# Edge lists by folded rows: keys in fp32, clamped edges extracted inside the exchange, scan parts behind the histogram

## The chip, the cores and the metric

One core of one Trainium2 chip. The metric is device microseconds of one execution of the program. Engines: TensorE (PE), VectorE (DVE), ScalarE (ACT), GpSimd (POOL); SyncE (SP) issues most of the plain transfers.

## What is computed

One graph block, in two layers. The first mixes a pair representation `x` (128 x 32 tokens of 64 features) with a protein pair table (128 x 128 x 64) and a compound pair table (32 x 32 x 64), all layer-normed:

```
ab1, ab2 = sigmoid(lin(z_norm)) * lin(z_norm)          # gated projections, 32 channels each
block1 = einsum('bikc,bkjc->bijc', protein_processed, ab1)
block2 = einsum('bikc,bjkc->bijc', ab2, compound_processed)
x = x + sigmoid(lin(z_norm)) * lin(ln(block1 + block2))
```

The second is a graph attention over 4096 nodes and 262144 random edges `(src, dst)`, drawn from 0 to 16383, then four experts of which two are used:

```
h = x @ W_gat;  e = leaky_relu(a_src[src] + a_dst[dst])
alpha = softmax of e over the edges of each dst;  agg = segment_sum(h[src] * alpha, dst)
scores = mean over heads of layernorm(agg);  w = softmax(top2(scores))
x = x + sum over experts of w_e * (gelu(x W1_e + b1_e) W2_e + b2_e)
```

Indices from 4096 on are outside the 4096 nodes: a `src` is clamped to 4095, an edge with such a `dst` is dropped. So there are two kinds of edges: plain ones (about one in sixteen) with both ends inside, whose rows must be gathered one by one, and clamped ones (`src` at least 4095), of which only the number per `dst` matters.

## The kernel before

All loops are unrolled and every engine runs its own list in the written order; semaphores join them. Each partition p holds 2048 of the edges and later owns the 32 nodes 32p to 32p+31.

*Keys.* VectorE makes `dst * 4096 + src + 1` for plain edges and 0 for others into `work` (L1057 to L1063). `compact` (L1067) takes the largest 24 of each of 16 chunks of 128 columns with `MAX8` (eight largest of a row) and `MATCH_REPLACE8` (writes 0 over them), which gives `cand1`, 384 columns. ScalarE counts the keys and prepares the clamped keys, and GpSimd multiplies them together (`clamped_keys`, L495).

*Norms.* `total`, `center`, `square`, `total_sq`, `divide` norm 172 tiles in groups; `rstd` (L1165) releases the last divisions on GpSimd. TensorE projects 16 banks of x, 4 of compound, 16 of protein; ScalarE takes the sigmoid of each and `read_bank` on VectorE multiplies.

*Exchange.* `merge` (L1167) sorts `cand1` down to the 176 largest in 22 rounds, with twelve banks read between rounds. From them eight bf16 features per key are made (L1182 to L1208); they go to DRAM and come back turned (L414 to L416). In 64 *shows* TensorE multiplies them with `owner_w` so that each partition sees, for each of the 128 rows, the keys that it owns as large values; VectorE takes the top eight of each (L1302) into `coll`. The same loop holds the last eight protein banks, the block products (`blocks`, L859), the channel norm, four updates of x, and the token norm.

*Behind the shows.* `compact` over `coll` (L1330), `node_row_parts` (the 24 numbers of each node, stored to DRAM as `node_rows`), and a second `merge` into `recv`. After its first four rounds of eight, indices are ready, and GpSimd gathers one slot (128 rows) per indirect DMA, 160 of them (L545), in parts `PARTS` 0 to 112, 112 to 152, 152 to 176. Each part is scanned (`scan_part`, L1423) and stored; 32 indirect DMAs then fetch the last slot of each node (the tails, L561).

*Clamped edges.* `compact(clamped, ...)` gives 768 columns `ccand`, its first round while the features travel, the other five after the second merge, with the reductions `dslot` between them. They are counted in six blocks: VectorE compares two digits with all values (`onehots`, L1413), TensorE multiplies (64 matmuls per block, L961), which gives a histogram. Order on VectorE: block 0, scan part 0, block 1, scan parts 1 and 2, blocks 2 to 5. Then the final softmax terms, expert gates and the output (from L1605).

## Time and profile before

| | |
|---|---|
| median of 3 runs | 568.33 us (565.03 to 568.66) |
| profiled execution | 573.71 us, span 571.6 us |
| busy: PE, DVE, ACT, POOL | 281.4, 432.9, 153.4, 288.0 us |
| mean granted TensorE clock | 0.659 |

All times in the text are from the start of the span of the profiled execution. A window shows how long each engine was busy in a stretch; PEclk is the granted clock of TensorE, 1.00 being 2.4 GHz and 0.50 being 1.2 GHz. In the chain, each piece is what released the next one. In a timeline, the bracket says how long the engine was idle before the instruction and what ended that.

### The profile page before, as it was taken

How to read it: one execution, taken by the hardware profiler on the slowest of the kernel's cores; microseconds unless marked ns; L12 is line 12 of the kernel's file. 1: busy time of each engine (PE TensorE's matmuls, PEld its weight loads, DVE VectorE, ACT ScalarE, POOL GpSimd, SP SyncE). 2: the span in 40 equal slices, each digit the busy share in tenths (PEclk: the TensorE clock that was granted, in tenths of full speed). 3: DMA queues.
4: the chain of work that ended last, by engine and by line, in shares of the span. 5: the costliest groups of instructions: out<-in, count | busy, mean ns of one | idle time of the engine just before them, and what ended most of it. 6: DMA issues, size and time to landing. Idle time of an engine off the chain costs nothing.

```text
span 571.6 us, 4407 instructions
## 1 busy us (share of the span) xinstructions
PE 281.4 (49%) x1195; PEld 166.6 (29%) x1195; DVE 432.9 (76%) x1112; ACT 153.4 (27%) x304; POOL 288.0 (50%) x289
## 2 busy tenths in 40 slices
PE   0002988918968268605767206502800299993000
PEld 0001334706835062201212104302500177772000
DVE  5999668997797999999999993096018945604997
ACT  0652562412210114409999700000000000001100
POOL 9975649700010000777777777677773577000082
PEclk9999995968976556956576655555555555555555
DMA  8970000010000000011110111103111111000001
GB/s 251 202 122 1 0 1 1 0 43 10 1 2 0 0 2 28 10 10 10 11 11 10 10 10 11 10 7 105 10 10 40 28 10 11 2 0 2 0 0 73
DMA packets 28701, 15.20 MB, mean 27 GB/s; under 512 B 24020, under 2 KB 27172, under 8 KB 28164
## 3 DMA queue, kind: packets, MB, share of 16 engines
q1 hardware_dynamic: 20836, 11.96, 8.4%
q0 software_dynamic: 6608, 2.82, 5.7%
q10 hardware_dynamic: 1232, 0.13, 0.3%
q8 instruction: 10, 0.16, 0.1%
q14 instruction: 15, 0.12, 0.1%
HBM read 10.93 MB, written 3.96 MB: 26 GB/s over the span
## 4 chain that ended last, share of the span: by engine, by line
DVE 32%; POOL 28%; PE 24%; issue 11%; DMA 3%; ACT 1%; POOLq 0%; DVEq 0%; SPq 0%
POOL stage_c L545 27%; PE bank L961 11%; DVE cand L1073 3%; PE bank L809 3%; DVE stage_c L1302 2%; DVE xin L1704 2%; DVE stage_b L1700 2%; DVE cand L1173 2%; PE bank L828 2%; DMA stage_c<-in_L_ffn_edge_index 2%; DVE stage_a L1418 2%; DVE stage_c L1083 1%; DVE xn L1083 1%; PE bank L795 1%; PE bank L896 1%
## 5 line engine op out<-in xcount | busy, mean ns | idle before, releaser
L545 POOL DMA_INDIRECT stage_c<-node_rows,senti x160 | 156.0, 975 | 115.3 <-DVE senti L1339 65.2
L961 PE MATMUL bank<-stage_a 128*128 128x128 bf16 x384 | 97.5, 435 | 97.3 <-DVE stage_a L1418 97.3
L961 PEld LDWEIGHTS bank<-stage_a 128*128 128x128 bf16 x384 | 67.8, 178 | 126.9 <-DVE stage_a L1418 98.7
L1418 DVE TENSOR_TENSOR stage_a<-bank,bdc 128x8192 bf16<-128x8192 bf16 x12 | 52.4, 4418 | 15.2 <-PE bank L961 15.1
L737 ACT ACTIVATE stage_a<-stage_a,rows 128x176 f32<-128x176 bf16 x128 | 43.9, 461 | 20.6 <-DVE stage_a L1363 20.6
L936 PE MATMUL bank<-xnT,w1s 64*128 64x512 f32 x64 | 25.6, 888 | 41.1 <-ACT hid L717 34.6
L1433 DVE TENSOR_TENSOR stage_c<-stage_c,dslot 128x448 f32<-128x448 f32 (+2 forms) x3 | 2.2, 735 | 53.9 <-DMA stage_c<-node_rows,senti 53.9
L561 POOL DMA_INDIRECT stage_c<-slot_rows,taili x32 | 30.2, 944 | 21.8 <-DMA slot_rows<-stage_c 12.4
L1302 DVE MAX8 stage_c<-bank 128x8 f32<-128x176 f32 x128 | 34.9, 332 | 6.9 <-PE bank L896 6.6
L1394 DVE TENSOR_REDUCE dslot<-stage_a 128x176 f32<-128x5632 f32 x4 | 38.8, 9702 | 0.0
L593 POOL TENSOR_TENSOR stage_b<-stage_b,stage_c 128x704 f32<-128x704 f32 x4 | 7.4, 1868 | 57.4 <-DVE stage_c L1693 57.4
L896 PE MATMUL bank<-stage_c,owner_w 128*128 128x176 bf16 x128 | 20.6, 273 | 28.1 <-DVE stage_c L1302 14.2
L746 ACT ACTIVATE stage_c<-stage_c 128x448 f32<-128x448 f32 (+2 forms) x6 | 2.1, 390 | 112.7 <-DVE stage_c L1448 112.7
L535 POOL CAST bdc<-count_i 128x2048 bf16<-128x2048 int32 x1 | 1.9, 1893 | 50.6 <-PE bank L865 50.6
L772 ACT ACTIVATE stage_c<-stage_c 128x384 f32<-128x384 f32 x1 | 0.5, 522 | 85.7 <-DVE stage_c L1611 85.7
L517 POOL TENSOR_TENSOR stage_a<-stage_a,stats 128x1024 f32<-128x1024 f32 (+1 forms) x11 | 19.7, 1824 | 7.0 <-DVE stats L1165 5.7
L809 PE MATMUL bank<-bdz,tT 128*128 128x384 f32 x32 | 21.1, 753 | 0.0
L896 PEld LDWEIGHTS bank<-stage_c,owner_w 128*128 128x128 bf16 x128 | 10.6, 110 | 36.0 <-DVE stage_c L1302 21.2
L784 PE MATMUL bank<-ident,w_nat 128*128 128x128 f32 x1 | 0.4, 447 | 41.7 <-DMA mask<-in_L_conv_z_mask 41.7
L1083 DVE MATCH_REPLACE8 stage_c<-stats,stage_c 128x128 f32<-128x128 f32 x80 | 21.0, 282 | 0.0
L936 PEld LDWEIGHTS bank<-xnT,w1s 64*128 64x128 f32 x64 | 6.4, 246 | 47.6 <-ACT hid L717 38.1
L828 PE MATMUL bank<-bdp,tT 128*128 128x128 f32 x128 | 19.4, 297 | 0.0
(331 smaller groups left out, 700.8 us busy)
## 6 DMA issues: line engine op xcount, KB each, us to landing
stage_a<-in_L_conv_protein_pair SPq DMA_DIRECT2D x8, 512.0 KB, 7.8
stage_c<-node_rows,senti POOLq DMA_INDIRECT x160, 2.4
stage_c<-in_L_ffn_edge_index SPq DMA_DIRECT2D x2, 1024.0 KB, 7.0
slot_rows<-stage_c SPq DMA_DIRECT2D x1, 1344.0 KB, 4.7
xin<-in_x SPq DMA_DIRECT2D x1, 1024.0 KB, 12.7
out<-xin SPq DMA_DIRECT2D x2, 352.0 KB, 2.7
stage_c<-slot_rows,taili POOLq DMA_INDIRECT x32, 2.4
slot_rows<-stage_c SPq DMA_DIRECT2D x1, 480.0 KB, 2.5
```

What stands on the lines that cost most here:

```text
L545: g.indirect_dma_start(out=gath[:, l, :], out_offset=None, in_=node_rows[:, :], in_offset=bass.IndirectOffsetOnAxis(ap=locali[:, 2, l:l + ...
L561: g.indirect_dma_start(out=agg_in[:, j, :], out_offset=None, in_=slot_rows[:, :], in_offset=bass.IndirectOffsetOnAxis(ap=taili[:, j:j + 1] ...
L737: ins = a_.activation(segd[:, h % 2, j, :], seg[:, j, :], ACT.Copy, scale=rows[:, j, HF + HEADS + h:HF + HEADS + h + 1])
L809: p_.matmul(ps[:, 0:6 * E], tT[:, b, m, :], bdz[:, :, :].rearrange("p a b -> p (a b)"), start=False, stop=True, skip_group_check=True).the ...
L828: mm = p_.matmul(ps[:, 2 * E * m:2 * E * (m + 1)], tT[:, b, m, :], bdp[:, :, :].rearrange("p a b -> p (a b)"), start=False, stop=True, ski ...
L896: mm = p_.matmul(ps, owner_w[:, row % RPT, :], keys, start=True, stop=True, skip_group_check=True)
L936: mm = p_.matmul(bank[q][:, :], w1s[E * q:E * (q + 1), e, :], xnT[E * q:E * (q + 1), 4 * b:4 * b + 4, :].rearrange("p t n -> p (t n)"), st ...
L961: mm = p_.matmul(pair_ps, high[:, :, c], low[:, :, c], start=(b == 0 and c == 0), stop=(b == OHB - 1 and c == PAIRS - 1))
L1083: v.match_replace(part, dest[:, take * c + 8 * r:take * c + 8 * r + 8], part, 0.0) \
L1302: v.max(coll[:, 8 * k:8 * k + 8], bank[4 + m % 2][:, SLOTS * r:SLOTS * (r + 1)]) \
L1394: v.tensor_reduce(dslot[:, h], segd[:, h % 2].rearrange("p j l -> p l j"), AX.X, ALU.add) \
L1418: ins = v.tensor_tensor(onehot[:, b % 2, h].rearrange("p k (a c) -> p k a c", c=REP), every_k.to_broadcast([P, 64, OHC // REP, REP]), coun ...
```

## The change

Keys are made as `(4096 - dst) * 4096 - src`, positive for a `dst` inside, in two VectorE passes, the first of which waits for a ScalarE pass (`src_less`). The row of 2048 is then *folded*: maximum and minimum of its halves, and again of the maxima, to 1024, 512, 256 and 128. The 128 last maxima are kept whole; of the four arrays of minima the largest 16, 24, 32 and 40 are taken by `sweep_keys`. That is a list of 240 (`LIST`), which needs no first merge: it is made into features right behind the weights, with 240 columns. All 16 protein banks move into the shows, and the compound banks are read before them. `left`, the clamped keys, is made on VectorE; `clamped_rest` folds it and extracts 640 columns inside the show loop at show 31. The GpSimd products and one ScalarE count are gone. `coll` is reduced by columns (its first two of eight whole, the third and fourth by three rounds, the rest by one), so that the second merge reads 288 columns. `node_row_parts` stands behind its ninth round. The histogram has five blocks; scan part 0 stands before the last one, scan parts 1 and 2 behind the histogram and `own_scores`. On SP's queue the sources come before the targets and 13 parameter loads before the pair tables. Places of other steps in the show loop (`AT_...`) are moved to fit. `make_features` is the old code at 240 columns, with a clamp at 0 ahead and keys turned by `16777216 - key`.

```diff
-CH1, TAKE1 = 128, 24
-NCH1 = EC // CH1
-W1 = NCH1 * TAKE1
+FOLDS = (1024, 512, 256, 128)
+TAKES = (16, 24, 32, 40)
+LIST = FOLDS[-1] + sum(TAKES)
 SLOTS = 176
-CH2, TAKE2 = 128, 40
 Y2 = P * 8
-NCH2 = Y2 // CH2
-W2 = NCH2 * TAKE2
+TAKE23, TAKE4 = 24, 8
+W2 = 2 * P + TAKE23 + TAKE4
+EMPTY = float(NODES * NODES)
 RPG = 2
 FEATS = 8
 RPT = P // FEATS
 PENALTY = 2.0 ** 17
-CH3, TAKE3 = 128, 48
-NCH3 = EC // CH3
-W3 = NCH3 * TAKE3
+KEPT3 = 512 + 24 + 8 + 24 + 16 + 8
+W3 = 640
...
-SCAN_BEFORE = (1, 2, 2)
+SCAN_BEFORE = 4
...
+    AT_CLAMPED = 31
+    AT_TURN_AB, AT_BLOCKS, AT_SUM, AT_CENTER, AT_SUMSQ, AT_SCALE, AT_TURN_NB = 33, 34, 43, 45, 47, 49, 50
...
+    left = clamped
+    hp1, hq1 = work[:, 0:1024], work[:, 1024:2048]
+    hp2, hq2, hr, fs = (left[:, 512 * n:512 * (n + 1)] for n in range(4))
+    hx, fy = work[:, 0:512], work[:, 512:1024]
+    hq3, hx1, fx2 = (work[:, 1024 + 256 * n:1280 + 256 * n] for n in range(3))
+    hm, hn = left[:, 0:256], left[:, 256:512]
+    hb, hz, fw, fc = (left[:, 512 + 128 * n:640 + 128 * n] for n in range(4))
+    CLAMPED_TAKES = ((fc, 24), (fw, 8), (fx2, 24), (fy, 16), (fs, 8))
...
+        sp.dma_start(esrc, edges[0].rearrange("(p c) -> p c", p=P)).then_inc(src_in, 16)
         sp.dma_start(edst, edges[1].rearrange("(p c) -> p c", p=P)).then_inc(edges_in, 16)
-        sp.dma_start(esrc, edges[0].rearrange("(p c) -> p c", p=P)).then_inc(edges_in, 16)
         sp.dma_start(xin[:, :, :], x.rearrange("a i j e -> (a i) j e")).then_inc(x_in, 16)
 
+        for dst, src in loads[len(loads) // 2 + 3:]:
+            sp.dma_start(dst, src, allow_slow_non_contiguous=True).then_inc(params_in, 16)
...
+        act.wait_ge(limits_set, 3)
+        act.wait_ge(src_in, 16)
+        a_.activation(src_less, esrc, ACT.Identity, bias=limits[:, 0:1]).then_inc(src_shifted, 1)
+        act.wait_ge(edges_in, 16)
+        a_.activation(dst_left, edst, ACT.Relu, bias=limits[:, 1:2], scale=-1.0).then_inc(act_, t.up())
         act.wait_ge(act_, t.n)
-        a_.activation(clamped, clamped, ACT.Relu)
-        a_.activation(dst_ok, dst_ok, ACT.Relu).then_inc(clamped_parts, 1)
+        a_.activation(yscratch, dst_left, ACT.Sign, accum_out=counts[:, 0:1]).then_inc(clamped_parts, 1)
...
+                ps, keys = bank[4 + m % 2][:, LIST * r:LIST * (r + 1)], turned_feats[:, row // RPT, :]
...
+        dve.wait_ge(src_shifted, 1)
+        dve.wait_ge(edges_in, 16)
+        v.scalar_tensor_tensor(ktmp, edst, -float(NODES), src_less, ALU.mult, ALU.subtract).then_inc(vec, t.up())
+        settle()
+        v.scalar_tensor_tensor(work, esrc, float(LAST), ktmp, ALU.is_lt, ALU.mult).then_inc(vec, t.up())
+        settle()
+
+        for n, width in enumerate(FOLDS):
+            source = work if n == 0 else larger_of[n - 1]
+            larger = larger_of[n] if width > FOLDS[-1] else cand1[:, 0:width]
+            a, b = source[:, 0:width], source[:, width:2 * width]
+            v.tensor_tensor(larger, a, b, ALU.max).then_inc(vec, t.up())
+            v.tensor_tensor(smaller_of[n], a, b, ALU.min).then_inc(*((keys_folded, 1) if n == 0 else (vec, t.up())))
+            settle()
+        dve.wait_ge(clamped_parts, 1)
+        v.scalar_tensor_tensor(left, esrc, float(LAST), dst_left, ALU.is_ge, ALU.mult).then_inc(vec, t.up())
...
+        def sweep_keys(r, replace):
+
+            taken = FOLDS[-1]
+            for n, (take, width) in enumerate(zip(TAKES, FOLDS)):
+                if r < take // 8:
+                    top = cand1[:, taken + 8 * r:taken + 8 * r + 8]
+                    if not replace:
+                        v.max(top, smaller_of[n]).then_inc(vec, t.up())
+                    elif r < take // 8 - 1:
+                        v.match_replace(smaller_of[n], top, smaller_of[n], NONE).then_inc(vec, t.up())
+                taken += take
+            settle()
...
+        sweep_keys(0, False)
+        sweep_keys(0, True)
         total_sq(0)
         total_sq(1)
+        sweep_keys(1, False)
         dve.wait_ge(std_x, 1)
         v.reciprocal(xr[:, 1], xr[:, 0]).then_inc(vec, t.up())
         settle()
         v.scalar_tensor_tensor(xr[:, 2], tssq[:, 0:XT], 1.0 / E, xr[:, 1], ALU.mult, ALU.mult).then_inc(vec, t.up())
         settle()
         v.tensor_tensor(xr[:, 2], xr[:, 2], xr[:, 1], ALU.mult).then_inc(var2_x, 1)
+        sweep_keys(1, True)
         dve.wait_ge(std2_x, 1)
         v.reciprocal(xr[:, 3], xr[:, 3]).then_inc(vec, t.up())
         settle()
         v.tensor_tensor(trstd[:, 0:XT], xr[:, 1], xr[:, 3], ALU.mult).then_inc(rstd, 1)
+        sweep_keys(2, False)
+        sweep_keys(2, True)
+        sweep_keys(3, False)
+        sweep_keys(3, True)
+        sweep_keys(4, False)
...
+        make_features()
...
+        for n in range(NX, EARLY):
+            read_bank(n)
...
-        merge(cand1, sent, lambda r: read_bank(NX + read_after.index(r)) if r in read_after else None)
...
-        compact(clamped, ccand, CH3, NCH3, TAKE3, rounds=range(1))
...
+        def clamped_rest():
+
+            def halves(ap):
+                return ap[:, 0:ap.shape[1] // 2], ap[:, ap.shape[1] // 2:]
+
+            def split(larger, smaller, a, b):
+                v.tensor_tensor(larger, a, b, ALU.max).then_inc(vec, t.up())
+                v.tensor_tensor(smaller, a, b, ALU.min).then_inc(vec, t.up())
+
+            dve.wait_ge(normed, len(groups))
+            split(hp1, hq1, *halves(left))
+            settle()
+            split(hp2, hq2, *halves(hp1))
+            split(hr, fs, *halves(hq1))
+            settle()
+            split(ccand[:, 0:256], hq3, *halves(hp2))
+            split(hx, fy, hq2, hr)
+            settle()
+            split(hx1, fx2, *halves(hx))
+            v.memset(ccand[:, KEPT3:W3], 0.0).then_inc(vec, t.up())
+            settle()
+            split(hm, hn, hq3, hx1)
+            settle()
+            split(ccand[:, 256:384], hb, *halves(hm))
+            split(hz, fw, *halves(hn))
+            settle()
+            split(ccand[:, 384:512], fc, hb, hz)
+            settle()
+            for r in range(3):
+                taken = 512
+                for source, take in CLAMPED_TAKES:
+                    if r < take // 8:
+                        v.max(ccand[:, taken + 8 * r:taken + 8 * r + 8], source).then_inc(vec, t.up())
+                    taken += take
+                settle()
+                taken = 512
+                for source, take in CLAMPED_TAKES:
+                    if r < take // 8 - 1:
+                        v.match_replace(source, ccand[:, taken + 8 * r:taken + 8 * r + 8], source, NONE).then_inc(vec, t.up())
+                    taken += take
+                settle()
...
+            elif m == AT_CLAMPED:
+                clamped_rest()
...
-        compact(coll, cand2[:, :], CH2, NCH2, TAKE2, between=between_rounds)
+        token_scale()
+
+        by_place = coll.rearrange("p (k c) -> p c k", c=8)
+        spare_places = rows[:, :, :].rearrange("p j r -> p (j r)")
+        third, rest = spare_places[:, 0:2 * P], spare_places[:, 2 * P:6 * P]
+        v.tensor_copy(third.rearrange("p (c k) -> p c k", c=2), by_place[:, 2:4, :]).then_inc(vec, t.up())
+        v.tensor_copy(rest.rearrange("p (c k) -> p c k", c=4), by_place[:, 4:8, :]).then_inc(vec, t.up())
+        settle()
+        for r in range(TAKE23 // 8):
+            v.max(cand2[:, 2 * P + 8 * r:2 * P + 8 * r + 8], third).then_inc(vec, t.up())
+            if r == 0:
+                v.tensor_copy(cand2[:, 0:2 * P].rearrange("p (c k) -> p c k", c=2), by_place[:, 0:2, :]).then_inc(vec, t.up())
+                v.max(cand2[:, 2 * P + TAKE23:W2], rest).then_inc(vec, t.up())
+            settle()
+            if r < TAKE23 // 8 - 1:
+                v.match_replace(third, cand2[:, 2 * P + 8 * r:2 * P + 8 * r + 8], third, 0.0).then_inc(vec, t.up())
+                settle()
...
+            elif r == AT_ROWS:
+                node_row_parts()
...
-        compact(clamped, ccand, CH3, NCH3, TAKE3, between=between_sweeps, rounds=range(1, TAKE3 // 8))
-        v.tensor_scalar(cidx, ccand, -1.0, None, ALU.add).then_inc(vec, t.up())
+        v.tensor_scalar(cidx, ccand, -1.0, float(NODES), ALU.mult, ALU.add).then_inc(vec, t.up())
...
+        for h in range(HEADS):
+            dve.wait_ge(weighted, h + 1)
+            v.tensor_reduce(dslot[:, h], segd[:, h % 2].rearrange("p j l -> p l j"), AX.X, ALU.add).then_inc(dslot_done, 1)
...
+            if b == SCAN_BEFORE:
+                scan_part(0)
             onehots(b)
...
+        for n in range(1, len(PARTS) - 1):
+            scan_part(n)
```

## Rows read from the trace of the kernel before

**Rows 1.** the page, chain of work that ended last, shares by line
```profile
POOL stage_c L545 27%; PE bank L961 11%; DVE cand L1073 3%; PE bank L809 3%; DVE stage_c L1302 2%; DVE xin L1704 2%; DVE stage_b L1700 2%; DVE cand L1173 2%; PE bank L828 2%; DMA stage_c<-in_L_ffn_edge_index 2%; DVE stage_a L1418 2%; DVE stage_c L1083 1%; DVE xn L1083 1%; PE bank L795 1%; PE bank L896 1%
```

**Rows 2.** timeline of GpSimd: start, us, line, operation, count, idle before it
```profile
228.88 1.09 POOL L545 DMA_INDIRECT stage_c<-node_rows,senti  x1 [65.18 <-DVE senti L1339]
...
486.04 0.94 POOL L561 DMA_INDIRECT stage_c<-slot_rows,taili  x1 [0.30 <-issue]
```

**Rows 3.** the page, DMA issues: last number is median us to landing
```profile
stage_c<-slot_rows,taili POOLq DMA_INDIRECT x32, 2.4
```

**Rows 4.** chain from 440 us on: start, us, what
```profile
453.78 64.78 PE bank L961 x256
```

**Rows 5.** windows: busy us (count) per engine, PEclk, DMA share, GB/s
```profile
489.50:524.50 35.00, 30.50 (x122) 21.47 (x120) 9.04 (x19) 0.00 (x0) 0.00 (x0) 0.50 0.00 0
```

**Rows 6.** windows of the front, columns as in rows 5
```profile
18.42:43.13 24.71, 0.85 (x3) 0.47 (x3) 23.80 (x122) 15.85 (x13) 19.65 (x17) 1.00 0.98 161
43.13:52.53 9.40, 3.06 (x12) 1.74 (x12) 8.93 (x25) 1.36 (x2) 3.77 (x2) 1.00 0.00 2
52.53:86.50 33.97, 27.44 (x56) 9.88 (x56) 24.41 (x37) 19.02 (x32) 18.51 (x18) 0.99 0.00 0
86.50:118.50 32.00, 26.78 (x152) 18.66 (x152) 29.10 (x77) 12.41 (x24) 24.21 (x12) 0.80 0.00 1
118.50:123.29 4.79, 0.00 (x0) 0.00 (x0) 4.46 (x23) 0.00 (x0) 0.00 (x0) 0.63 0.00 0
130.70:199.52 68.82, 50.41 (x338) 36.51 (x337) 56.06 (x160) 13.92 (x24) 2.25 (x2) 0.77 0.00 1
199.52:228.88 29.36, 21.62 (x78) 12.82 (x80) 28.84 (x130) 9.53 (x15) 0.00 (x0) 0.56 0.04 15
```

**Rows 7.** timeline of ScalarE, its start
```profile
15.22 1.28 ACT L637 ACT_TABLE_LOAD   x1 [15.22 <-issue]
...
23.26 2.00 ACT L641 ACTIVATE stage_b<-stage_c,limits 128x2048 f32<-128x2048 int32 x1 [2.81 <-POOL per_dst L491]
```

**Rows 8.** groups by shape, VectorE, 20 to 50 us: busy us, mean ns
```profile
L1073 DVE MAX8 cand<-xn 128x8 f32<-128x128 f32 x48 | 9.5, 269 | 0.0
```

**Rows 9.** groups by shape, VectorE, 52 to 130 us
```profile
L1170 DVE MAX8 sent<-cand 128x8 f32<-128x384 f32 x22 | 12.0, 547 | 0.3
```

**Rows 10.** chain, 20 to 36 us
```profile
23.76 4.17 DVE xn L1083 x16
```

**Rows 11.** chain, 95 to 101 us
```profile
98.38 1.46 PE bank L818 x8
```

**Rows 12.** windows of one line: L828 (protein banks), then L865 (blocks)
```profile
134.12:147.40 13.28, 6.95 (x49) 5.81 (x49) 1.00 0.00 0
...
150.41:161.37 10.96, 7.87 (x64) 7.79 (x64) 1.00 0.01 2
```

**Rows 13.** windows of the shows, columns as in rows 5
```profile
129.70:133.30 3.60, 3.58 (x15) 2.87 (x16) 1.70 (x10) 0.38 (x1) 0.00 (x0) 0.50 0.00 0
133.30:150.00 16.70, 15.76 (x125) 12.60 (x123) 13.01 (x43) 7.08 (x15) 0.00 (x0) 1.00 0.01 1
```

**Rows 14.** timeline of VectorE in the shows
```profile
161.57 1.61 DVE L1302 MAX8 stage_c<-bank 128x8 f32<-128x176 f32 x6 [0.29 <-PE bank L896]
```

**Rows 15.** timeline of ScalarE, first and last of its weighting
```profile
256.79 4.09 ACT L737 ACTIVATE stage_a<-stage_a,rows 128x176 f32<-128x176 bf16 x12 [20.58 <-DVE stage_a L1363]
...
318.72 2.78 ACT L737 ACTIVATE stage_a<-stage_a,rows 128x176 f32<-128x176 bf16 x8
```

**Rows 16.** timeline of VectorE: end of second merge, start of second scan part
```profile
247.90 0.56 DVE L1170 MAX8 recv<-cand 128x8 f32<-128x384 f32 x1
...
426.79 0.55 DVE L1433 TENSOR_TENSOR stage_c<-stage_c,dslot 128x160 f32<-128x160 f32 x1 [30.99 <-DMA stage_c<-node_rows,senti]
```

**Rows 17.** the page, costliest groups: count, busy us, mean ns, idle before
```profile
L1418 DVE TENSOR_TENSOR stage_a<-bank,bdc 128x8192 bf16<-128x8192 bf16 x12 | 52.4, 4418 | 15.2 <-PE bank L961 15.1
...
L1394 DVE TENSOR_REDUCE dslot<-stage_a 128x176 f32<-128x5632 f32 x4 | 38.8, 9702 | 0.0
```

194 lines of the change are left out of this document (64 added, 130 removed).

## The prediction

> **What bounds the kernel now.** I read the chain of work that ended last first, then cut the span at its turning points and read the stretches one by one. The largest piece of the chain is GpSimd's row of indirect gathers [rows 1]. So the kernel is a front that ends when the first gather starts, then a GpSimd row of fixed length, then an end. The gathers start at 228.9 and the 32 tail gathers behind them end their issue at 487.0 [rows 2]; with 2.4 us to land [rows 3] the tails are there at 489.4. In the kernel of before they are not the last thing wanted: VectorE comes to them only at 524.5, because the last 64.8 us of histogram matmuls run until 518.6 [rows 4, 5]. These 35 us are what the new order of VectorE's work is after; the front is what the folds and merges are after.
>
> **The first stretches** [rows 6]. Before, the keys are ready at 18.4, they are swept until 43.1, weights prepared until 52.5, and then `total(2)` opens the stretch of layer norms, which ends in `rstd` at 86.5.
>
> *Keys.* VectorE now waits for `src_less` of ScalarE. ScalarE has 19 parameter loads and a table load in front of it, until 16.5, and its pass over 2048 elements takes 2.0 us [rows 7]: VectorE starts at 18.5, when before it had finished all four passes. Two passes remain, 2.3 each by the slope of the next paragraph: 23.2.
> *Folds.* A `MAX8` takes 269 ns at 128 columns and 547 at 384, so 1.09 ns per column; in a row of independent ones each costs 0.20 us (9.5 us for 48) [rows 8, 9]. I price elementwise fp32 work and `MAX8` alike: 0.20, 0.34, 0.62, 1.18 us at 128, 256, 512, 1024. Eight fold instructions: 2 x 2.34, with waits 5.1. `left` is one more pass, 2.3: 30.6.
> *Sweeps.* Old: 48 `MAX8` and 32 replacements, 9.5 + 32 x 0.26 = 17.9. A replacement with its value load is 0.26 (4.17 for 16) [rows 10]. New: 2, 3, 4, 5 `MAX8` at 1024, 512, 256, 128 are 6.6; 1, 2, 3, 4 replacements (0.07 more each) are 4.9; nine waits near 0.1 make 12.4. The other 6.8 us of the old stretch lose some 0.8 of waiting, which sweeps now cover. So 30.6 + 12.4 + 6.0 = 49.0, against 43.1.
> *Weights.* The stretch took 9.4 us with 3.8 us of GpSimd's division in it, and VectorE's small operations there are slow; the division now falls beside sweeps, which had 19.7 us of GpSimd work beside them without harm [rows 6]. Bounds of the saving 0 and 3.8; I take 3, nearer the full overlap: 55.4.
> *Features.* 4.8 us before at 176 columns [rows 6]; 240 columns and one operation more, between 5.2 and 6.5, I take 5.9: 61.3. Nothing hides them now.
>
> So the norms start 8.8 us later. Nothing in that lockstep of VectorE, ScalarE, TensorE and GpSimd changes, and its 34.0 us stay: `rstd` at 95.3. The protein loads move behind 13 parameter loads on SP's queue, perhaps 8 us later, and are wanted only from 61 on: nothing. GpSimd's two products over 2048 elements go from work that nobody waited for: nothing; had they held up the division, their absence would already be in the weights.
>
> **The exchange.** Old: first merge 32.0, features 4.8, their trip through DRAM 7.4 [rows 6]. The merge goes and the trip is over long before. In its place the four compound banks must be projected and read before the first show: the last of them left TensorE at 99.8, 13.3 after `rstd` [rows 11]; with its sigmoid and the next transposes 14.4: first show at 109.7. The saving is 44.2 - 14.4 = 29.8.
>
> The shows pay most of it back. (a) All 16 protein banks now sit in them, one per two shows. Six banks of four pairs went through in 13.28 us at the full clock, 2.21 each, TensorE-bound (15.8 us busy of 16.7) [rows 12, 13]. Four matmuls of 240 instead of 176 columns add 64 x 4 / 2.4 GHz = 0.11; 16 x 2.3 less the transposes missing at the end is 36. (b) `clamped_rest` stands at show 31 on VectorE with nothing beside it: splits of 2x1024, 6x512, 6x256, 6x128 at the prices above are 9.3, ten top-8s and five replacements 5.7, waits 1.4: 16.4. TensorE's shows and transposes are queued behind `keys_taken`, and everything later on VectorE. (c) The second half, old: from the last block at 161.4 to 199.5, 38.1 us, of which 32 shows of two `MAX8` from PSUM. Six of them took 1.61, 0.27 each [rows 14], so 17.2, leaving 20.9 for channel and token work with its waits. With 64 columns more each costs 0.07 more: 0.68 per show. 24 shows of 0.68 are 16.3; the eight under blocks are TensorE's: eight blocks took 10.96 with two shows each [rows 12], with one 9.7. Sum 16.3 + 9.7 + 20.9 = 46.9, and 2 for a cold restart (below): 49. Shows end at 109.7 + 36 + 16.4 + 49 = 211, against 199.5.
>
> *The clock.* In the old trace TensorE had nothing to do from 118.5 on [rows 6]; it restarted at a granted clock of 0.50, that is 1.2 GHz, for 3.6 us, and then ran at 2.4 [rows 13], hence the 2 us; the bounds are 0 and the whole of the eight blocks at half speed, about 10. The Trainium skill, page "TensorE: Matmul & The Clock Gate", section "HAM oscillation — how this bites in real kernels", says that idle gaps put the clock back to its low level and that each burst after them starts cold; the trace agrees at 129.7. By it the 16 us hole would cost a cold restart as I charged, and more if the short bursts after it count as gaps too.
>
> **Behind the shows.** Old 29.4. The compaction of `coll` goes: 40 `MAX8` and 32 replacements, 16.3. Columns come: two strided copies 0.9, three rounds over 256, one copy, one top-8 over 512, together 4.4. Merge rounds are 288 wide, not 384: 0.2 less, five of them, 1.0. But `rows` is now made after the ninth merge round, and GpSimd waits for `rows_stored` before its first gather: four rounds more of 1.05, and a store that used to be hidden, 2.4 by the nearest transfer [rows 3]. 29.4 - 16.3 + 4.4 - 1.0 + 4.2 + 2.4 = 23.1. The first gather starts at 234, about 5.4 later than before.
>
> **Gathers and the end.** From first gather to last tail 258.1 us of GpSimd, with two VectorE scans in it, unchanged. VectorE's late work must stay inside. Weighting took from 256.8 to 321.5, 27.9 to 92.6 after the first gather [rows 2, 15]; its start moves with the second merge, which ended 19.6 behind the first gather [rows 16] and now ends about 11 behind it (it starts 7 after the shows, and 22 rounds of 1.05 with `rows` between are 26.7): `seg` is there near +19, the fourth weighting ends at +84, the last reduction of 9.7 at +94, the first pair of comparisons of 4.4 each at +103 [rows 17]. Five blocks of 16.2 follow (64.8 / 4), with one gap of 2: +186. The second scan part starts when 152 gathers have landed, at 426.8 before, +197.9 [rows 16]. The histogram fits with 11 us to spare, so the 35.0 us [rows 5] shrink to about 1.8 for the branch behind the tails: -33.2. The 47.1 us after 524.5 stay.
>
> Span: 571.6 + 5.4 - 33.2 = 543.8. The profiled execution took 573.7 against a span of 571.6, so 545.9 like for like; it lies 5.4 above the median of 568.33, and as much of that may have been TensorE's histogram, which leaves the chain, I carry half over: **543 us**, 4.5% faster.
>
> **Rivals.**
> 1. *The histogram still ends the chain.* For: 11 us is a thin cover under estimates of late stages. Against: the block time is steady. If the last block ends at +205, the second scan starts 8 to 10 late and the tails with it: 552. From +198 on it decides.
> 2. *The clock stays low after the hole at show 31,* because TensorE then works in short bursts only. For: 0.77 is the mean over the old shows with dips [rows 6]. Against: after the old hole full speed came in 3.6 us. Blocks +7, projections of the last layer +3: 553. The Trainium skill's page "TensorE: Matmul & The Clock Gate" (section "HAM oscillation — how this bites in real kernels") points this way.
> 3. *Slower than before: the protein half runs at 1.2 GHz throughout.* Then each bank costs about 4.3, not 2.3: 16 x 2.0 = 32 more, and 575. It needs more than 25 us lost in the front; against it the same mix ran full from 133.3 to 150 [rows 13].
> 4. *The change does not free the end:* a general path or a wait that keeps tails behind all else. With 33 us not won, 576. The new order has no such wait that I find.
> 5. *Front shorter than I think:* `MAX8` over 240 PSUM columns less dear and restarts free: 533.
>
> **Chances.** Forecast 538 to 549: 0.52; rival 1 0.12, rival 2 0.14, rival 3 0.04, rival 4 0.05, rival 5 0.13. Range 532 to 557. Within 1% is about what this measurement can tell from no change: 562.7 to 574. Faster by over 1% 0.88, within 0.06, slower 0.06.
>
> **What would show it.** Right: `ktmp` near 18.5, `rstd` near 95, last `MAX8` of the shows near 211, first gather near 234, histogram end before the second scan part, and a chain with GpSimd's gathers and tails and no long L961 piece. Wrong: a first gather before 225 or after 245, idle GpSimd between scan and tails, or show periods of 4 us.

## The result, and the profile after

| | us, median | lowest to highest | runs |
|---|---|---|---|
| before | 570.2 | 565.03 to 578.93 | 10 |
| changed | 37469.63 | 37463.35 to 37484.38 | 10 |

The changed kernel takes 65.9 times as long (95% interval 65.70 to 66.02). Every kernel here, changed or not, has executions that are slower than its fastest by 1.5% or more; medians and ranges below are of all executions, but ratios, and differences between the times of two kernels, leave those out. Nothing in the forecast's sum is near that; what decided is a branch that I had left at one line in a rival. First lines from the profile of the changed kernel: its span, the chain that ended last by engine and by line (it answers to [rows 1]), and two groups (count, busy us, mean ns, idle before).

```profile
span 37466.0 us, 188175 instructions
...
DMA 28%; DVE 22%; issue 20%; PE 15%; POOL 11%; DVEq 2%; ACT 1%; POOLq 1%; SPq 0%; ACTq 0%
DMA stage_a<-state_rows,stage_a 16%; DMA state_rows<-stage_a 12%; PE bank L988 11%; POOL stage_a L577 10%; DVE stage_a L1619 4%; DVE stage_a L1626 4%; PE bank L992 3%; DVE stage_a L1624 2%; ACT stage_a L761 1%; DVE stage_a L1650 1%; DVE stage_a L1640 1%; DVE stage_a L1609 1%; DVE stage_a L1612 1%; DVE stage_a L1628 1%; DVE stage_a L1604 1%
...
L988 PE MATMUL bank<-ident,stage_a 128*128 128x128 f32 x16384 | 4251.4, 441 | 12102.2 <-DVE stage_a L1612 12102.2
...
L577 POOL DMA_INDIRECT stage_a<-node_rows,stage_a x4096 | 3922.6, 958 | 7595.6 <-DVE stage_a L1606 6903.0
```

The gathers and the histogram are gone from the chain. In their place stand lines that [rows 1] doesn't have at all: 2048 steps with indirect DMAs from and to `state_rows` and `node_rows` (two a step are the L577 group) and eight TensorE matmuls at L988 each. These are the body of the *general path*, a loop over all 2048 columns of the edge list that takes 128 edges a step. It is entered when `flag` is set, and `flag` is set when the edges counted by kind and the edges kept in the two lists differ by more than 0.5 (L1537). Two timelines (start, us, what, idle before), of GpSimd first and then of VectorE, show where it begins.

```profile
248.85 1.09 POOL L544 DMA_INDIRECT stage_c<-node_rows,senti  x1 [60.45 <-DMA node_rows<-rows]
```

```profile
511.23 0.59 DVE L1571 MEMSET stage_c<- 128x640 f32 x1 [44.63 <-issue]
...
527.73 0.15 DVE L1594 COPY stage_a<-stage_a 128x1 f32 x1 [0.24 <-DVE stage_a L1584]
...
542.02 0.17 DVE L1650 TENSOR_TENSOR stage_a<-stage_a,bank 128x20 f32<-128x20 f32 x1 [0.55 <-PE bank L992]
```

Up to 511 us this is an ordinary execution: first gather at 248.85 (answers to [rows 2], 228.88), tails landed at 511. Then the state is blanked, and a step of the loop starts at 527.73 and writes its row at 542. Without the first 527.7 us and the final part, some 47 us as in the kernel before, 37466 - 527.7 - 47 = 36891 us are left, 18.0 us a step.

### The profile page after: what moved, and what is told of

The parts are those of the page before. It is cut to its first block, busy times and chain, and to the rows that moved or that the text cites. A ratio compares the mean times of both kernels' runs of the same rounds, so it can differ in the third digit from the quotient of the medians.

```text
span 37466.0 us, 188175 instructions
## 1 busy us (share of the span) xinstructions
PE 7408.7 (20%) x25707; PEld 5860.4 (16%) x25707; DVE 11698.0 (31%) x55978; ACT 571.9 (2%) x2347; POOL 8213.8 (22%) x8481
## 4 chain that ended last, share of the span: by engine, by line
DMA 28%; DVE 22%; issue 20%; PE 15%; POOL 11%; DVEq 2%; ACT 1%; POOLq 1%; SPq 0%; ACTq 0%
DMA stage_a<-state_rows,stage_a 16%; DMA state_rows<-stage_a 12%; PE bank L988 11%; POOL stage_a L577 10%; DVE stage_a L1619 4%; DVE stage_a L1626 4%; PE bank L992 3%; DVE stage_a L1624 2%; ACT stage_a L761 1%; DVE stage_a L1650 1%; DVE stage_a L1640 1%; DVE stage_a L1609 1%; DVE stage_a L1612 1%; DVE stage_a L1628 1%; DVE stage_a L1604 1%
## 5 line engine op out<-in xcount | busy, mean ns | idle before, releaser
L988 PE MATMUL bank<-ident,stage_a 128*128 128x128 f32 x16384 | 4251.4, 441 | 12102.2 <-DVE stage_a L1612 12102.2
L582 POOL DMA_INDIRECT state_rows<-stage_a x2048 | 2083.7, 1017 | 20744.4 <-DVE stage_a L1650 20272.6
L988 PEld LDWEIGHTS bank<-ident,stage_a 128*128 128x128 f32 x16384 | 3647.9, 328 | 12705.5 <-DVE stage_a L1612 12705.5
L577 POOL DMA_INDIRECT stage_a<-node_rows,stage_a x4096 | 3922.6, 958 | 7595.6 <-DVE stage_a L1606 6903.0
L985 PE MATMUL bank<-ident,stage_a 128*128 128x128 f32 x4096 | 1629.6, 501 | 10055.1 <-DVE stage_a L1606 10055.1
L992 PE MATMUL bank<-stage_a 128*128 128x20 f32 x4096 | 1260.9, 391 | 7675.1 <-DVE stage_a L1640 7675.1
L985 PEld LDWEIGHTS bank<-ident,stage_a 128*128 128x128 f32 x4096 | 1026.2, 311 | 10289.8 <-DVE stage_a L1606 10289.8
L1619 DVE TENSOR_TENSOR stage_a<-bank,stage_a 128x512 f32<-128x512 f32 x2048 | 1415.3, 691 | 2903.4 <-PE bank L988 2903.4
L992 PEld LDWEIGHTS bank<-stage_a 128*128 128x128 f32 x4096 | 1026.3, 311 | 8278.6 <-DVE stage_a L1640 8278.6
L577 POOL DMA_INDIRECT stage_a<-state_rows,stage_a x2048 | 1932.9, 944 | 624.0 <-issue 624.0
L1622 DVE TENSOR_TENSOR stage_a<-stage_a 128x512 f32<-128x512 f32 x2048 | 1416.1, 691 | 69.6
L1626 DVE TENSOR_REDUCE stage_a<-stage_a 128x4 f32<-128x512 f32 x2048 | 1404.8, 686 | 70.6
```

The lines of the kernel that those rows point to most:

```text
L577: g.indirect_dma_start(out=row, out_offset=None, in_=table[:, :], in_offset=bass.IndirectOffsetOnAxis(ap=gi[:, col:col + 1], axis=0)) \
L582: g.indirect_dma_start(out=state_rows[:, :], out_offset=bass.IndirectOffsetOnAxis(ap=gi[:, 3:4], axis=0), in_=new_row, in_offset=None, bou ...
L985: p_.matmul(bank[0][:, 0:P], dst1.to_broadcast([P, P]), ident[:, :], start=True, stop=True).then_inc(gen_same, 1)
L988: mm = p_.matmul(bank[1][:, P * h:P * (h + 1)], escore[:, h:h + 1].to_broadcast([P, P]), ident[:, :], start=True, stop=True)
L992: p_.matmul(bank[2][:, 0:HEADS + HF], same, payload, start=True, stop=True).then_inc(gen_summed, 1)
L1619: v.tensor_tensor(others, v3(bank[1][:, :], P), same.unsqueeze(1).to_broadcast([P, HEADS, P]), ALU.mult) \
```

## Experiments: where the 37 ms come from

**The general path in the kernel before.** The flag's threshold is -1 instead of 0.5, so the same path is always taken.

```diff
-        v.tensor_scalar(flag[:, :], bank[5][:, 0:1], -1.0 if force_general else 0.5, ...)
+        v.tensor_scalar(flag[:, :], bank[5][:, 0:1], -1.0, ...)
```

> The kernel before with its flag always set: the general path over all edges although none is missing. If the price of that path is its own and none of the change's: 37.4 to 37.6 ms, 18 us for each of 2048 steps. If the changed kernel's general path is slower by something in the change, clearly less than 37.4.

Measured: 37458.43 us. One line of its groups:

```profile
L996 PE MATMUL bank<-ident,stage_a 128*128 128x128 f32 x16384 | 4250.8, 441 | 12108.0 <-DVE stage_a L1560 12108.0
```

It is a single execution. The mean of a matmul is 441 ns and there are 16384, as in the changed kernel, and the time is within 0.1% of it. The change made the general path no dearer; it made the kernel enter it.

**How many edges are missing.** Folding this case's edges by the written rules gives the answer on paper: all 16435 plain edges are kept, but of 49244 clamped ones only 49223. `fc` has up to 29 keys in a row where 24 are taken (9 lost), `fw` up to 10 where 8 are (3 lost), `fy` up to 18 where 16 are (9 lost): 21. Two kernels set the threshold on either side.

```diff
-... -1.0 if force_general else 0.5, None, ALU.is_gt)
+... -1.0 if force_general else 21.5, None, ALU.is_gt)    # and 20.5 in the other
```

> The changed kernel with its narrow takes; only the flag's threshold on missing edges is 21.5 instead of 0.5, so up to 21 lost edges go unanswered (they stay lost: that part of the result is left out). Theory A, 21 clamped edges lost and nothing else: no general path, and 1 to 3 us less than the run with wide takes, which has five more top-8s and four more replacements, or the same if these are hidden. Theory B or C: more are lost, or another number: 37.5 ms.

> As the run above with the threshold at 20.5. Theory A with exactly 21 lost edges: the general path, about 37.5 ms. If fewer than 21 are missing: about 550 us. The two thresholds together read off the number.

Measured: 567.56 us at 21.5 and 37473.93 us at 20.5. So exactly 21 edges are missing. The kernel at 21.5 leaves them out of the counts of the clamped edges. (The expectation speaks of five top-8s and four replacements less than with the wide takes below; by the edits it is three and three. Whether they show in the time, four executions from 558.98 to 574.4 us do not tell.)

**Wider takes.** 32, 16 and 24 instead of 24, 8 and 16.

```diff
-KEPT3 = 512 + 24 + 8 + 24 + 16 + 8
+KEPT3 = 512 + 32 + 16 + 24 + 24 + 8
-    CLAMPED_TAKES = ((fc, 24), (fw, 8), (fx2, 24), (fy, 16), (fs, 8))
+    CLAMPED_TAKES = ((fc, 32), (fw, 16), (fx2, 24), (fy, 24), (fs, 8))
-            for r in range(3):
+            for r in range(4):
```

> The changed kernel took 37.5 ms because the general path ran (a loop of 2048 steps). Theory A: the clamped extraction keeps too few columns. The drawn edges, folded by hand in the order of clamped_rest, put up to 29 positive keys into the 128 minima fc of which 24 are kept (3 rows over), up to 10 into fw (8 kept, 2 rows over), up to 18 into fy (16 kept, 5 rows over): 21 clamped edges are lost, and any missing edge sets the flag. Here the takes are 32, 16, 24, 24, 8 instead of 24, 8, 24, 16, 8, which holds them all; still 640 columns. A expects the general path gone and 543 to 560 us: my 543 for the rest of the change, plus up to 15 because the shows of the changed kernel end near 225 and not 211. Theory B, the plain keys, their exchange or the arithmetic of the keys on ScalarE lose the edges: 37.5 ms as before. Theory C, a fault in the flag or its wait: 37.5 ms as well.

Measured: 566.68 us, ratio to the kernel before 0.995 (0.991 to 0.999). The branch is not taken. But 543 was forecast and only 0.5% is gained, which is no difference to speak of, so a second question is open: what did the steps of the sum miss? Its trace is read in the next section. In this kernel and in the one at 21.5 the terms that each node adds to the softmax for itself are wrong: `own_scores` writes `fin` before scan parts 1 and 2 write `carry` over the same words of `stage_c`. The general path computes them anew, so the changed kernel hides this second fault. From `mend` on it is mended.

**One short list alone.** `mend` (below) with `fc` back at 24.

> mend with the take of the fold list fc back at 24 as in the changed kernel, the others (fw 16, fy 24) left wide. By folding this case's edges fc has 29 places in its fullest row and loses 9 edges in 3 rows. Theory (a single list short by a few edges is enough for the general path): 37.46 ms. Rival (the general path needed the sum of the losses, or another count): about 566 us.

Measured: 37673.13 us. By the folds nine edges are lost, in three rows of 128, and that is enough. The 200 us over the changed kernel lie in the loop (GpSimd's wait ahead of its gathers is 7102 us in all, against 6903); why is open, and this is one execution.

## Experiments: what the forecast of the ordinary path missed

First the timeline of VectorE in `wide_takes`, at the turning points of the sum.

```profile
17.05 2.29 DVE L1051 SCALAR_TENSOR_TENSOR stage_b<-stage_c,stage_b 128x2048 f32<-128x2048 int32 x1 [11.00 <-ACT stage_b L637]
...
26.62 2.29 DVE L1064 SCALAR_TENSOR_TENSOR stage_c<-stage_c,stage_b 128x2048 f32<-128x2048 int32 x1
```

```profile
59.05 2.93 DVE L1008 TENSOR_REDUCE stats<-stage_a 128x8 f32<-128x512 f32 x3
...
87.25 1.00 DVE L1206 RECIPROCAL stats<-stats 128x136 f32<-128x136 f32 x1 [0.98 <-ACT stats L659]
...
102.76 0.73 DVE L1349 MAX8 stage_c<-bank 128x8 f32<-128x240 f32 x2
...
105.66 7.77 DVE L1267 COPY bdc<-cpk 32x256 f32<-32x256 f32 x4
```

And windows of it (busy us and count of PE, PEld, DVE, ACT, POOL; granted clock; DMA share; GB/s), to be read beside [rows 6, 13]:

```profile
120.00:130.00 10.00, 10.00 (x79) 8.20 (x79) 7.25 (x22) 4.34 (x10) 0.00 (x0) 1.00 0.01 2
...
140.00:150.00 10.00, 8.82 (x68) 6.64 (x66) 8.54 (x23) 3.81 (x8) 0.00 (x0) 1.00 0.00 0
150.00:160.00 10.00, 0.00 (x0) 0.00 (x0) 9.76 (x25) 0.00 (x0) 0.00 (x0) 0.66 0.00 0
160.00:170.00 10.00, 2.04 (x11) 1.99 (x11) 8.97 (x31) 0.00 (x0) 0.00 (x0) 0.50 0.00 1
170.00:180.00 10.00, 10.00 (x52) 9.80 (x52) 2.92 (x8) 0.00 (x0) 0.00 (x0) 0.50 0.01 2
...
210.00:220.00 10.00, 5.75 (x17) 2.50 (x16) 6.30 (x14) 0.00 (x0) 0.00 (x0) 0.50 0.00 0
```

The front came early (first show at 102.76, forecast 109.7). Most of that is not the change's doing. The 16 projections of x in the norm stretch run at one of two paces, and the place where the pace changes differs between executions of the same code. Here are TensorE's timeline in `wide_takes`, the same in `mend` (a later run, with no difference ahead of this place), and a window of TensorE in `mend`.

```profile
71.56 0.91 PE L801 MATMUL bank<-bdz,tT 128*128 128x384 f32 x2
```

```profile
72.17 1.65 PE L801 MATMUL bank<-bdz,tT 128*128 128x384 f32 x2
...
95.10 1.65 PE L801 MATMUL bank<-bdz,tT 128*128 128x384 f32 x2
```

```profile
80.00:95.00 15.00, 15.00 (x26) 1.00 0.00 1
```

In `wide_takes` four of the 16 pairs took 1.65 us and the others 0.91; in the kernel before and in `mend_diag` it was nine at 1.5 to 1.65, in `mend` all 16. From the start of `total(2)` to `rstd` that goes with 29.2, 34.0, 34.0 and 40.5 us: each slow bank costs 0.9. The ratio of the two paces, 1.8, is that of the block matmuls further down at granted clocks of 0.50 and 1.00 (1.75 and 0.98 us), but here the clock column says 1.00 at the slow pace too, so it does not show the cause.

After the first show two stretches were dearer than forecast. Four small copies at 105.66 take 7.77 us. And behind `clamped_rest`, which leaves TensorE idle from 148 to 167, the clock is 0.50 for the rest of the shows: eight block shows at 2.39 us each, updates 4.4 apart. The runs below take these apart.

**The base.** `mend` is `wide_takes` with `own_scores` behind the scans.

```diff
-        own_scores(t)
         for n in range(1, len(PARTS) - 1):
             scan_part(n)
+        own_scores(t)
```

> Base of the runs that follow: the wide takes (fc 32, fw 16, fy 24), and own_scores called behind scan_part(1) and scan_part(2) instead of ahead of them, since its results in fin share words of stage_c with the scans' wgt and carry. It is the whole computation. The own scores are seven small VectorE instructions (some 2 us) that move from before scan part 1 to behind scan part 2, while the tails are fetched for 40 us more. Theory (VectorE has 45 us of idle time there): same time as wide_takes, profiled span 559 to 563 us. Rival (scan part 2 and the tails start earlier by the 2 us): span 2 us shorter, no more, as part 1 waits for its gathers.

Measured: 568.79 us over 11 runs (559.48 to 577.91), ratio 0.983 (0.975 to 0.992). The order costs nothing that shows. Its profiled execution has a span of 576.1 us, outside the 559 to 563 expected: with all 16 projections at the slow pace its first show is at 113.0 instead of 102.8, so I use it for no differences of times from the start.

**The copies.** `mend_diag` moves `compound_diagonals()` from show 1 to show 9.

```diff
-            if m == 1:
+            if m == 9:
                 compound_diagonals()
```

> mend, with compound_diagonals() behind show 9 instead of show 1. In wide_takes its first copy at 105.66 took 7.77 us against 1.58 us in the kernel before, while GpSimd was still dividing the protein groups (to about 112.8). Theory (VectorE's copy is held up by GpSimd's tensor work at the same time, not by its own size): behind show 9 (about 123) each of the four copies takes under 2 us, PE's idle stretch at 105 to 113 goes, and with it the step down of the granted clock, so the first gather comes 5 to 9 us earlier than in mend. Rival (the copy has its length from its strided access): 7 to 8 us again, now behind show 9, first gather unchanged.

Measured: 558.84 us (556.4 to 562.9). That is 3.5 us below `mend` run beside it, whose comparable executions took 559.48 to 565.25; these ranges overlap, so the times alone do not prove the gain, and the traces must. The line of the copies in both traces (count, ns min/median/max, first and last start), and what GpSimd did beside them in `wide_takes`:

```profile
L1267 DVE COPY bdc<-cpk x4: 368/1811/3682, 105.7 to 113.1; 32x256 f32<-32x256 f32 x4
```

```profile
L1267 DVE COPY bdc<-cpk x4: 356/372/378, 122.4 to 123.6; 32x256 f32<-32x256 f32 x4
```

```profile
104.20 2.86 POOL L529 TENSOR_TENSOR stage_b<-stage_b,mask 128x1024 f32<-128x1024 f32 x1
...
109.04 3.75 POOL L532 TENSOR_TENSOR stage_b<-stage_b,mask 128x2048 f32<-128x2048 f32 x1
```

The same four copies take 0.37 us each when GpSimd is idle, and up to 3.7 beside its mask products (L529 to L532), which end at 112.8: the last copy ends just behind them. In the trace of `mend` the same line takes 9.16 us, again until the products end. In the kernel before they stood at 134 and took 1.58 together. The Trainium skill, page "SBUF — State Buffer", section "Who interferes with whom", says that VectorE and GpSimd share one pair of ports as an exclusive lock and that a copy can be among the operations that take it; these rows agree. My own expectation had put it on the divisions; it was the products behind them. From the first show to `clamped_rest` it is 39.5 us now, where `wide_takes` had 45.8 and `mend` 47.3.

**The hole.** `late_clamp` also moves `clamped_rest()` out of the shows to just before its result is used.

```diff
-            elif m == AT_CLAMPED:
-                clamped_rest()
...
+        clamped_rest()
         v.tensor_scalar(cidx, ccand, -1.0, float(NODES), ALU.mult, ALU.add)
```

> mend_diag, and clamped_rest() taken out of the shows and put just ahead of the one-hot digits (before cidx), where VectorE waited 10.2 us for more_summed and then 5.2 and 7.5 us for the weighted segments. Theory A (clamped_rest costs its own 18.6 us on the path to the first gather and, by the hole it leaves on TensorE, a granted clock of 0.50 for the shows behind it: 8 block shows of 2.39 us instead of 1.2 to 1.4, the rest slower too): no hole at show 31, the clock stays near 1.0 from the protein banks to the updates, shows 32 to 63 in about 49 us instead of 62, first gather 18.6 + 12 us earlier than in mend_diag, span 525 to 533 us. Theory B (the second half is slow for its own chain of waits, whatever the clock): only the 18.6 us come back, span about 536 to 540. In both the histogram stays hidden: it ended 13 us before scan part 1, and 18.6 us of work are put where 23 us are idle, of which I count at least 10 as free.

Measured: 530.83 us (528.23 to 536.69), ratio 0.926 (0.915 to 0.938), 30 below `mend_diag`. The `MAX8` of the shows in both (first and last start), and TensorE's block shows (start, us, what):

```profile
L1349 DVE MAX8 stage_c<-bank x128: 385/395/418, 108.4 to 225.7; 128x8 f32<-128x240 f32 x128
```

```profile
L1349 DVE MAX8 stage_c<-bank x128: 386/395/417, 99.1 to 189.4; 128x8 f32<-128x240 f32 x128
```

```profile
170.53 1.75 PE L857 MATMUL bank<-stage_b,stage_a 128*128 128x32 f32 x8
172.92 1.75 PE L857 MATMUL bank<-stage_b,stage_a 128*128 128x32 f32 x8
```

```profile
140.47 0.98 PE L857 MATMUL bank<-stage_b,stage_a 128*128 128x32 f32 x8
141.73 0.98 PE L857 MATMUL bank<-stage_b,stage_a 128*128 128x32 f32 x8
```

The shows are 27.0 us shorter (117.3 to 90.3): the 18.6 of `clamped_rest` and 8.4 more, and the blocks come every 1.26 us, not every 2.39. That is theory A, with 27 rather than 31. The pace of the blocks goes with the hole in every trace: seven executions with TensorE idle ahead of the blocks have them 2.39 us apart (`wide_takes`, `flag_above_21`, `mend`, `mend_diag`, `old_order`, and `warm_hole` and `warm_full` below), three without have 1.26 (`late_clamp`, `rows_at_4`, `warm_over`). From the first block to the last `MAX8` of the shows it is 58.0 to 61.5 us in the seven and 49.3 to 52.6 in the three. The two spans differ by 31.2, but not all of that is the edit's: the first show of this execution was 9.3 us earlier, with no difference in code ahead of it, and the 160 gathers took 5.0 us longer (210.3 against 205.3, one of them 5.65; why was not tried). In its new place `clamped_rest` is hidden:

```profile
261.41 0.15 DVE L1454 TENSOR_SCALAR more_i<-bank 128x2 int32<-128x2 f32 x1
261.48 19.21 DVE L1457 TENSOR_REDUCE dslot<-stage_a 128x176 f32<-128x5632 f32 x2
```

There is no idle time ahead of L1454, where `wide_takes` waited 10.18 us in the same place, and VectorE still waits 8.39 us for gathers ahead of scan part 1.

**Is it the clock?** Again `mend_diag`, with `clamped_rest` in its old place, but TensorE kept at work beside it with dummy matmuls: 50, then 165, then 192.

```diff
+            if m == AT_CLAMPED + 2:
+                pe.wait_ge(bank_read, NX + NCP + NPR)
+                for _w in range(50):        # 165, 192
+                    p_.matmul(bank[2][:, 0:LIST], owner_w[:, 0, :], turned_feats[:, 0, :], start=True, stop=True, ...)
```

> mend_diag, with clamped_rest at show 31 as it was, and 50 dummy matmuls of a show's shape on TensorE behind show 33's (into a bank that nobody reads before it is written anew), so that it works through most of the 18.6 us in which VectorE is away. Nothing of the computation changes. Theory A (the idle hole lowers the clock): granted clock near 1.0 behind the hole, block shows 1.2 to 1.4 us instead of 2.39, first gather 9 to 13 us earlier than in mend_diag. Theory B (the second half's pace is set by waits, not by the clock): first gather within 2 us of mend_diag's.

> warm_hole with 165 dummy matmuls instead of 50. In warm_hole the 50 took 5.29 us (0.106 us each), and 13.8 us of the hole stayed idle, after which the clock was 0.50 again: so it told nothing. 165 should take 17.5 us and fill it. Theory A (TensorE's idle hole lowers the granted clock of the second half): clock near 1.0 behind the hole, block shows 1.2 to 1.4 us instead of 2.39, shows' length (first to last MAX8 of L1349's loop) 105 to 110 us against 117.3 in mend_diag. Theory B (the pace behind the hole is set by waits): length 116 to 119 us.

> warm_full with 192 dummy matmuls instead of 165. In warm_full the 165 took 17.08 us (0.1035 us each), TensorE stood idle for 1.98 us behind them, and the granted clock, 1.00 up to there, was 0.50 from 160 on, through the block shows. 192 take 19.9 us against a hole of 19.05, so TensorE is never idle and comes about 0.8 us late. Theory A (any stand of TensorE here takes the clock down, and it does not come back in the block shows): the clock stays 1.00 through the eight block shows, 1.26 us each as in late_clamp, shows' length 105 to 109 us against 115.3. Theory C (the clock falls for another reason, when the block shows begin behind clamped_rest): 0.50 and 2.39 us again, length 115 to 117.

Measured: 555.2, 552.16 and 550.35 us. The first said nothing about the clock: the 50 took 5.29 us and 13.8 us stayed idle. The other two are the test. Timeline of TensorE, `warm_full` and then `warm_over` (start, us, what, idle before it):

```profile
140.70 17.08 PE L893 MATMUL bank<-stage_c,owner_w 128*128 128x240 bf16 x165
159.75 0.38 PE L888 MATMUL bank<-stage_c,owner_w 128*128 128x240 bf16 x2 [1.98 <-DVE stage_c L1354]
...
162.87 1.75 PE L857 MATMUL bank<-stage_b,stage_a 128*128 128x32 f32 x8
```

```profile
140.21 19.84 PE L893 MATMUL bank<-stage_c,owner_w 128*128 128x240 bf16 x192
...
161.58 0.98 PE L857 MATMUL bank<-stage_b,stage_a 128*128 128x32 f32 x8
```

Windows of TensorE alone (us busy, count, granted clock), in the same order:

```profile
158.00:160.00 2.00, 0.25 (x3) 1.00 0.00 0
160.00:162.00 2.00, 2.00 (x12) 0.50 0.05 12
```

```profile
158.00:160.00 2.00, 2.00 (x23) 1.00 0.05 12
160.00:162.00 2.00, 2.00 (x22) 1.00 0.00 0
...
168.00:170.00 2.00, 2.00 (x22) 1.00 0.00 0
170.00:180.00 10.00, 4.19 (x20) 0.68 0.00 0
180.00:190.00 10.00, 8.65 (x26) 0.50 0.01 2
```

With 1.98 us of idle time left behind the dummies the clock is 0.50 through all eight block shows, though TensorE works 2.00 of 2.00 us there; with none it stays 1.00 and they take 1.26 us each. That speaks against theory C, with one execution each but in line with the other eight traces: the idle time makes the difference, as theory A says, and the full clock does not come back while the blocks run. The gain is smaller than theory A had it. Both runs missed their ranges: the shows' length is 115.3 us in `warm_full`, between what A and B gave, and 112.7 in `warm_over`, between A and C, where `mend_diag` has 117.3. The eight blocks take 9.0 us less in `warm_over` than in `warm_full`, but from the first block to the end of the shows only 5.5 are left of it (52.6 against 58.1). Behind the blocks TensorE only serves VectorE's shows, with waits of 1.2 to 1.7 us, and the clock falls in any case (0.68, 0.50). The medians, 552.16 and 550.35, lie closer than the spans, and their ranges overlap (550.78 to 553.22, 547.29 to 553.92): what the clock alone is worth in the whole time is not resolved by them. The Trainium skill's rule that my rival 2 cited ("TensorE: Matmul & The Clock Gate", section "HAM oscillation — how this bites in real kernels": idle gaps return the clock to its low level) agrees with what these two traces show behind the 1.98 us. That the clock then stayed low through 19 us of work without a gap is the traces' own.

## Experiments: the end, and one more wait

**The old order of the scans.** `old_order` is `mend` with part 0 ahead of one-hot block 1 and parts 1 and 2 ahead of block 2.

```diff
-            if b == SCAN_BEFORE:
-                scan_part(0)
+            for n, at in enumerate((1, 2, 2)):
+                if b == at:
+                    scan_part(n)
```

> mend with the scans put back into the histogram as in the kernel before: scan part 0 before one-hot block 1, parts 1 and 2 before block 2, so that three of the five blocks stand behind the last scan. Theory (my step on the end: what stands behind the last scan sets the end once it passes the tails' landing): last scan ends 216 us behind the first gather as in wide_takes, then one-hots 8.8 us and three blocks of 16.2 us on TensorE and 3 us of counting make 276; the tails are in at 260.5 behind the first gather; so the final part (L1657's place) starts 15 us later than in mend, span + 15 us. Rival (the end hangs on the gathers alone): no change.

Measured: 581.49 us, ratio to the kernel before 1.017 (1.008 to 1.025), where `mend` had 0.983. Its profiled execution has its first gather at 253.5, like `wide_takes` (253.2), so these two compare: VectorE's timeline of the end, `old_order` first.

```profile
493.13 8.78 DVE L1469 TENSOR_TENSOR stage_a<-bank,bdc 128x8192 bf16<-128x8192 bf16 x2 [7.81 <-PE bank L953]
525.46 0.28 DVE L1522 TENSOR_SCALAR histo<-bank,odd 128x64 f32<-128x64 f32 x1 [23.55 <-PE bank L953]
...
531.42 0.29 DVE L1656 TENSOR_TENSOR stage_c<-stage_c,present 128x128 f32<-128x128 f32 x1 [1.53 <-issue]
```

```profile
450.70 0.55 DVE L1484 TENSOR_TENSOR stage_c<-stage_c,dslot 128x160 f32<-128x160 f32 x1 [8.54 <-DMA stage_c<-node_rows,senti]
...
465.05 3.74 DVE L1510 TENSOR_TENSOR_SCAN stage_c<-stage_c 128x24 f32<-128x24 f32 x20
513.78 0.29 DVE L1657 TENSOR_TENSOR stage_c<-stage_c,present 128x128 f32<-128x128 f32 x1 [44.98 <-issue]
```

The final part starts at 531.42 instead of 513.78, 17.6 us later (15 expected), behind 23.55 us of waiting for L953's histogram. That is the wait of [rows 5] again, shorter because a block less stands behind it. The span is 17.7 us longer. The new order of the end is worth this much, and the forecast's step is confirmed.

**The stored rows.** `rows_at_4` is `late_clamp` with the node rows made in merge round 4 and the first indices in round 5.

```diff
-    AT_ROWS = 8
+    AT_ROWS = 4
-            if r == INDEX_FIRST // 8:
+            if r == INDEX_FIRST // 8 + 1:
```

> late_clamp with node_row_parts() called in merge round 4 instead of 8, and the first local index in round 5. In late_clamp gat_done was there at about 201.4, round 4's place came at 202.1, the rows were made at 206.5 to 209.7, stored by 212.0, and the first gather, which waited for that store, started at 212.88. Theory (the wait for the stored rows, rows 2 of the prediction, is set by the round in which the rows are made): shows' end to first gather 23.1 us becomes 18 to 19.5, span 521 to 523 us. Rival (gat_done or the index is late next): under 2 us gained.

Measured: 528.22 us, ratio 0.922 (0.914 to 0.931). From the last `MAX8` to the first gather 20.9 us instead of 23.1, less than expected: VectorE now waits for TensorE, whose last product took 7.02 us at the low clock against 4.26 in `late_clamp`. Chain, start, us, what:

```profile
201.15 7.02 PE bank L920 x32
...
208.19 0.70 DVE rows L1335
...
211.50 2.31 DMA node_rows<-rows
```

The granted clock in that stretch is 0.50. The intervals of this and `late_clamp` overlap; I call neither the faster. Both do the whole computation and beat the kernel before by 7 to 8%: the slowest execution of either (536.69, 530.07) is over 30 us below the fastest of the kernel before that ran beside it (567.82, 568.6).

## Why the prediction was wrong

It said 543 us (532 to 557) and 0.88 for faster; the kernel takes 37470. The step that failed is none of the sum's terms but rival 4, "a general path or a wait that keeps tails behind all else", for which it had 0.05 and 576: both the chance and the price. Beside it stands "The new order has no such wait that I find": I had looked for a wait, and put the general path at nothing without a reason. The extraction of the clamped keys was costed ("ten top-8s and five replacements") and never asked whether it keeps every key. The kernel before takes 48 of each of 16 chunks of 128 columns, where 24 clamped keys stand on average (49244 over 128 rows and 16 chunks); the fold lists have takes of 8, 16 and 24 against fullest rows of 10, 18 and 29. `wide_takes` and the two thresholds show that these 21 edges, and nothing else in the change, call the general path. The inputs were at hand, and counting needs no chip. A general path behind a flag has a price of its own, 18.0 us a step for 2048 steps, which `before_general` shows.

For the ordinary path the sum's own steps can be checked in `wide_takes`, whose extraction has three top-8s and three replacements more than what I costed (some 2.2 us, the whole of that term's difference):

| step | forecast | measured |
|---|---|---|
| VectorE starts the keys | 18.5 | 17.05 |
| `left` made | 30.6 | 28.9 |
| features made, `total(2)` starts | 61.3 | 59.05 |
| `rstd` | 95.3 | 88.25 |
| first show | 109.7 | 102.8 |
| shows before `clamped_rest` | 36 | 45.8 |
| `clamped_rest` | 16.4 | 18.6 |
| the shows behind it | 49 | 63.1 |
| shows' end to first gather | 23.1 | 23.0 |
| first gather | 234 | 253.2 |
| first gather to last tail issued | 258.1 | 257.6 |
| histogram's margin before scan part 1 | 11 | 13 |
| tails to the final part, and that part | 1.8 and 47.1 | 0.6 and 47.0 |

*Right:* keys, folds, sweeps, weights and features within 2.3 us; the 14.4 from `rstd` to the first show (14.5); the 23.1 behind the shows, with the wait for the stored rows; the gathers; and the end. The last is the largest term: the 33.2 us came (from the first gather to the end 307.6 us instead of 342.7, so 35.1), as L953's last piece ended at 437.7 and the scan started at 450.7, and `old_order` shows them from the other side.

*Mis-sized:* the norm stretch, 29.2 us where 34.0 were carried over. These 4.8 us are luck of the execution, as the number of slow projections shows, and in another (`mend`) it was 40.5. The shows before `clamped_rest`: each bank took 2.25 at the full clock, as forecast; 7.8 of the 9.8 us are the copies, for which my sum of this stretch has no term; the change moved them from 134 to 105, into GpSimd's products, and TensorE restarted cold behind them. `mend_diag` brings this stretch to 39.5. The shows behind it: "2 for a cold restart", with bounds 0 to 10, took 14.1 more than forecast; 9.4 of it are the eight blocks, 8 x 2.39 us against 9.7. Rival 2 named it, with 10 us and a chance of 0.14; `warm_over` shows its mechanism for the blocks, and in `late_clamp`, with no hole, the same shows take 49.9 (139.9 to 189.8) against my 49. Sum: -6.9 + 9.8 + 2.2 + 14.1 - 0.1 = +19.1 on the first gather, and -0.5 - 1.2 - 0.1 = -1.8 behind it: 17.3, where the spans, 560.8 and 543.8, differ by 17.0 (the rest is rounding). Even without the flag the time would have been above my range, which allowed for one of these at a time.

## What to carry to other kernels

Where a kernel keeps a fixed number of survivors and falls back to a slow path when one is lost, count the survivors on the inputs first; no cycle count matters until that is done. Before moving an operation, read what the neighbour engine does at its new place: 1.6 us of copies became 7.8. And a block of one engine's work that leaves TensorE idle cost, here, its own length plus the clock of what followed; put it where that engine waits anyway.
